# Input loads on two queues, one-word edge scatter, and logit weights formed by GpSimd and ScalarE

### Which function is being tuned?

```python
N, E, D, H, C = (1250, 20000, 768, 4, 192)
xn = layernorm(x)
x1 = relu(xn @ W_ah + b_ah)
for W, a_src, a_dst, b in 3 layers:
    h = (x1 @ W).reshape(N, H, C)
    as_n, ad_n = (h * a_src).sum(-1), (h * a_dst).sum(-1)
    e = leaky_relu(as_n[src] + ad_n[dst], 0.2)      # and one loop per node
    alpha = softmax of e over the edges of each dst
    out = relu(segment_sum(alpha * h[src], dst) + b)
x = x + relu(concat(outs) @ W_out + b_out)
x = x + moe(layernorm(x))                           # 8 experts, top 2, capacity
```

### What was edited?

x is loaded by the GpSimd queue, four tiles before and six after GpSimd's constants; W_ah is the first load of the SyncE queue, and the layers' biases follow the first layer's W. The first projection starts after four transposed tiles instead of six. The two ends of an edge are packed as two f16 in one 32-bit word, so that `place` has two operations instead of three, and TensorE one matmul of 400 columns instead of two of 200. The logit weights leave VectorE: GpSimd multiplies 768 elements of W by the row a at a time, 36 times, into two buffers, and ScalarE sums the four heads of a product with four activations, after the count store of groups 0 to 35.

```diff
 # SyncE
-            for t in range(NT):
-                sp.dma_start(X[:, t, :], x[t * T:(t + 1) * T, :]).then_inc(s_x[t], 16)
             sp.dma_start(W[0][:, :, :], W_ah.rearrange("(k p) n -> p k n", p=P)).then_inc(s_wah, 16)
...
+            for t in range(NT):
+                sp.wait_ge(s_x[t], 16)
+            sp.wait_ge(s_wah, 16)
             for l in range(LAYERS):
...
 # GpSimd
             g.dma_start(dstI[:, :], dst.rearrange("(p t) -> p t", p=T)).then_inc(s_edges, 16)
+            for t in range(X_EARLY):
+                g.dma_start(X[:, t, :], x[t * T:(t + 1) * T, :]).then_inc(s_x[t], 16)
...
+            for t in range(X_EARLY, NT):
+                g.dma_start(X[:, t, :], x[t * T:(t + 1) * T, :]).then_inc(s_x[t], 16)
             link(g.memset(mhalf[:, :], -0.5))
...
             g.memset(CTf, 0).then_inc(s_ctz, 1)
+
+            g.wait_ge(s_oh, 1)
+            for n in range(2 * LAYERS * KT):
+                l, k, sd = n // (2 * KT), n // 2 % KT, n % 2
+                if n % (2 * KT) == 0:
+                    g.wait_ge(s_wt if l == 2 else s_w[(l + 1) % 2], 16)
+                    g.wait_ge(s_aB, 32 * (l + 1))
+                if n >= 2:
+                    g.wait_ge(s_wu, n - 1)
+                Wk = Wt if l == 2 else W[(l + 1) % 2]
+                g.tensor_tensor(wprod[:, n % 2, :], Wk[:, k, :], aB[:, sd, :], ALU.mult).then_inc(s_wp, 1)
 # TensorE
-            permuted, transposed = 0, 6
-            for t in range(transposed):
+            permuted = 0
+            for t in range(X_EARLY):
                 xn_transposes(t)
...
-                            for i in range(2):
-                                mp = pe.matmul(PS[:, 4 + i, 0:ST], pick[n % RING][:, i, :], put[n % RING][:, :],
-                                               start=(n == 0), stop=(n == ET - 1))
-                            mp.then_inc(s_perm, 1)
+                            pe.matmul(PS[:, 4, 0:2 * ST], pick[n % RING][:, :], put_ends[n % RING],
+                                      start=(n == 0), stop=(n == ET - 1)).then_inc(s_perm, 1)
 # ScalarE
+            def logit_weights(n):
+                l, k, sd = n // (2 * KT), n // 2 % KT, n % 2
+                act.wait_ge(s_wp, n + 1)
+                if n >= 1:
+                    act.wait_ge(s_wu, n)
+                for h in range(HEADS):
+                    col = l * 2 * HEADS + sd * HEADS + h
+                    ins = act.activation(wjunk[:, h, :], wprod[:, n % 2, h * C:(h + 1) * C], ACT.Copy,
+                                         accum_out=wa[:, k, col:col + 1])
+                ins.then_inc(s_wu, 1)
+                if n % (2 * KT) == 2 * KT - 1:
+                    act.wait_ge(s_wu, n + 1)
+                    act.sem_inc(s_wa, 1)
...
             for i in range(COUNT_H):
-                count_store(2 * i)
-                h_store(H_FIRST + i)
-                count_store(2 * i + 1)
+                for g in (2 * i, 2 * i + 1):
+                    count_store(g)
+                    if g < 2 * LAYERS * KT:
+                        logit_weights(g)
+                    if g == 2 * i:
+                        h_store(H_FIRST + i)
 # VectorE
-                for i, end in enumerate((local1, other1)):
-                    v.tensor_scalar(pick[q][:, i, :], iota1[0:T, 0:P], slot1[:, ds(t, 1)], end[:, ds(t, 1)],
-                                    ALU.is_equal, ALU.mult)
-                v.tensor_scalar(put[q][:, :], iota1[0:T, 0:ST], tile1[:, ds(t, 1)], None,
-                                ALU.is_equal).then_inc(s_pick, 1)
+                v.tensor_scalar(pick[q][:, :], iota1[0:T, 0:P], slot1[:, ds(t, 1)], None, ALU.is_equal)
+                v.tensor_scalar(put[q][:, :], iota1[0:T, 0:ST], tile1[:, ds(t, 1)], ends_word[:, ds(t, 1)],
+                                ALU.is_equal, ALU.mult).then_inc(s_pick, 1)
...
-            for seg in range(NG // 4):
-                with v.Fori(seg * 2, seg * 2 + 2) as i:
-                    onehots(1, i * 2 + 1)
-                    add_counts(0, i * 2)
-                    onehots(0, i * 2 + 2)
-                    add_counts(1, i * 2 + 1)
-                while len(pending) > 2 * LAYERS * KT * (NG // 4 - 1 - seg) // (NG // 4):
-                    logit_weights(*pending.pop(0))
+            with v.Fori(0, NG // 2 - 1) as i:
+                onehots(1, i * 2 + 1)
+                add_counts(0, i * 2)
+                onehots(0, i * 2 + 2)
+                add_counts(1, i * 2 + 1)
```

More of the change, by code:

```diff
@@ L176, in gnn_moe @@
         region("region_c",
-               [("aB", [P, 2, D], F32), ("wa", [P, KT, 2 * HEADS_ALL], F32), ("wjunk", [P, 2, C], F32),
+               [("aB", [P, 2, D], F32), ("wa", [P, KT, 2 * HEADS_ALL], F32), ("wjunk", [P, HEADS, C], BF16),
                 ("one_row", [T, ET], F16), ("local1", [T, ET], F32), ("other1", [T, ET], F32), ("slot1", [T, ET], F32),
+                ("ends", [T, ET, 2], F16),
                 ("tile1", [T, ET], F32), ("cols", [T, 8, NT], F32), ("gbF", [1, NG], F32), ("gbI", [1, NG], I32),
@@ L188, in gnn_moe @@
                    ("posI", [T, 3, ET], I32)]
-                  + [(f"pick{i}", [T, 2, P], F16) for i in range(RING)] + [(f"put{i}", [T, ST], F16) for i in range(RING)],
+                  + [(f"pick{i}", [T, P], F16) for i in range(RING)] + [(f"put{i}", [T, ST], F32) for i in range(RING)],
                   [(f"oh_src{i}", [P, T], F16) for i in range(2 * GROUP)]
-                  + [(f"oh_dst{i}", [P, CW], F16) for i in range(2 * GROUP)]))],
+                  + [(f"oh_dst{i}", [P, CW], F16) for i in range(2 * GROUP)]
+                  + [("wprod", [P, 2, D], F32)]))],
                [("tt0", [T, N], F32), ("tt1", [T, N], F32), ("ex0", [T, N], F32), ("ex1", [T, N], F32),
@@ L212, in gnn_moe @@
         pick, put = ([tensors[f"{k}{i}"] for i in range(RING)] for k in ("pick", "put"))
+        ends = tensors["ends"]
+        ends_word = ends[:, :, :].rearrange("p t i -> p (t i)").bitcast(F32)
+        put_ends = [q[:, :].bitcast(F16) for q in put]
         oh_src, oh_dst = ([tensors[f"{k}{i}"] for i in range(2 * GROUP)] for k in ("oh_src", "oh_dst"))
-        (aB, wa, wjunk, sumx, nmean, sumsq, ve, mhalf, rstd, sjunk, srcI, dstI, key, other1, bucket, local1, inb, cum,
+        (aB, wa, wprod, wjunk, sumx, nmean, sumsq, ve, mhalf, rstd, sjunk, srcI, dstI, key, other1, bucket, local1, inb, cum,
          one_row, tot16, cols, colsI, tmpj, pos, posI, slot1, tile1, gbF, gbI, sorted_, UVr, den, rs) = (
-            tensors[k] for k in ("aB", "wa", "wjunk", "sumx", "nmean", "sumsq", "ve", "mhalf", "rstd", "sjunk", "srcI",
+            tensors[k] for k in ("aB", "wa", "wprod", "wjunk", "sumx", "nmean", "sumsq", "ve", "mhalf", "rstd", "sjunk", "srcI",
                                  "dstI", "key", "other1", "bucket", "local1", "inb", "cum", "one_row", "tot16", "cols",
@@ L254, in gnn_moe @@
         s_wt = sem("w2_for_logits_loaded")
+        s_bl = sem("layer_biases_loaded")
         s_hd = sems("h_written", 4)
@@ L261, in gnn_moe @@
             "x1_banks", "x1T_stored"))
-        s_h, s_he, s_wj, s_wa, s_lr, s_lre, s_lc = (sem(n) for n in (
-            "h_banks", "h_evacuated", "logit_weight_column", "wa_ready", "logit_row_banks", "logit_rows_stored",
+        s_h, s_he, s_wp, s_wu, s_wa, s_lr, s_lre, s_lc = (sem(n) for n in (
+            "h_banks", "h_evacuated", "logit_weight_products", "logit_weight_products_summed", "wa_ready", "logit_row_banks", "logit_rows_stored",
             "logit_columns"))
@@ L302, in gnn_moe @@
         ROUTED = NT - 2
-        X_LAG = 4
+        X_LAG = 2
+        X_EARLY = 4
+        X_PLACED = 7
+        X_AFTER_PLACE = {1: 7, 3: 8, 11: 9}
+        X_STORED = NT - X_LAG - X_EARLY
         PERM_FROM, PERM = 2, 10
@@ L321, in _ @@
         def _(sp):
-            for t in range(NT):
-                sp.dma_start(X[:, t, :], x[t * T:(t + 1) * T, :]).then_inc(s_x[t], 16)
             sp.dma_start(W[0][:, :, :], W_ah.rearrange("(k p) n -> p k n", p=P)).then_inc(s_wah, 16)
             sp.dma_start(b_ahT[:, :], b_ah.rearrange("(k p) -> p k", p=P)).then_inc(s_small, 16)
-            for l in range(LAYERS):
-                sp.dma_start(blT[:, l * KT:(l + 1) * KT],
-                             bl[l].rearrange("(k p) -> p k", p=P)).then_inc(s_small, 16)
+            for t in range(NT):
+                sp.wait_ge(s_x[t], 16)
+            sp.wait_ge(s_wah, 16)
             for l in range(LAYERS):
@@ L339, in _ @@
                 sp.dma_start(W[b][:, :, :], Wl[l].rearrange("(k p) n -> p k n", p=P)).then_inc(s_w[b], 16)
+                if l == 0:
+                    for i in range(LAYERS):
+                        sp.dma_start(blT[:, i * KT:(i + 1) * KT],
+                                     bl[i].rearrange("(k p) -> p k", p=P)).then_inc(s_bl, 16)
                 if l == 1:
@@ L542, in _ @@
                             mm.then_inc(s_x1, 1)
-                        if u < 3 and k % 2 and transposed < NT:
-                            xn_transposes(transposed)
```

(56 more changed lines are left out.)

### What did one profiled run look like?

One profiled execution on the slowest core, in us unless ns is written; L12 is line 12 of the kernel. 1 busy time (PEld: TensorE's weight loads), 2 busy tenths in 40 slices (PEclk: granted clock), 3 DMA queues, 4 the chain that ended last, 5 costly groups with the idle time before them and its releaser, 6 DMA issues.

```text
span 1489.8 us, 20048 instructions
## 1 busy us (share of the span) xinstructions
PE 1307.8 (88%) x7017; PEld 1097.1 (74%) x7017; DVE 1098.4 (74%) x2456; ACT 506.9 (34%) x799; POOL 82.7 (6%) x90
## 2 busy tenths in 40 slices
PE   2799999999899979999999999999999967999900
PEld 1455666666455549999988999989999967999900
DVE  5699899999689799999998889865344464544323
ACT  6200233333111115454545554562111114554400
POOL 2300000000000000000000000000000002111041
PEclk9999999999999999999999999999999978999955
DMA  5300004021032431223231824124333327666255
GB/s 149 108 1 0 16 22 170 26 78 49 13 109 88 147 97 42 65 76 121 74 122 42 306 70 141 67 85 113 94 94 86 91 87 200 223 201 208 78 160 181
DMA packets 100008, 152.77 MB, mean 103 GB/s; under 512 B 36804, under 2 KB 66836, under 8 KB 99920
## 3 DMA queue, kind: packets, MB, share of 16 engines
q1 hardware_dynamic: 71548, 113.75, 24.8%
q10 hardware_dynamic: 18420, 20.74, 4.4%
q0 software_dynamic: 9952, 17.11, 4.1%
HBM read 111.35 MB, written 40.18 MB: 102 GB/s over the span
## 4 chain that ended last, share of the span: by engine, by line
PE 45%; DVE 19%; DMA 4%; issue 4%; POOL 2%; ACT 1%; POOLq 0%; DVEq 0%; ACTq 0%
PE PS L656 16%; PE PS L731 13%; DVE junk L1189 9%; DVE pr L1232 4%; PE PS L765 3%; PE PS L767 3%; PE PS L766 3%; DVE tt L1224 3%; POOL gg L503 2%; DMA gg<-expert_rows,rowI 1%; DMA asB<-logit_rows 1%; PE PS L759 1%; PE PS L642 1%; DMA expert_rows<-ye 1%; PE PS L603 1%
## 5 line engine op out<-in xcount | busy, mean ns | idle before, releaser
L656 PE MATMUL PS<-hs,pr 125*125 125x193 f32 x2400 | 406.6, 330 | 21.4 <-DVE pr L1232 15.3
L656 PEld LDWEIGHTS PS<-hs,pr 125*125 125x125 f32 x2400 | 394.2, 189 | 31.1 <-issue 16.1
L563 PE MATMUL PS<-W,x1T 128*125 128x384 f32 x720 | 257.1, 485 | 1.1 <-ACT hsbuf L843 0.6
L886 ACT ACTIVATE ex<-tt,as 125x1250 f32<-125x1250 f32 x120 | 158.0, 1344 | 117.7 <-DVE tt L1224 117.7
L1232 DVE SCALAR_TENSOR_TENSOR pr<-ex,CT 125x1250 f32<-125x1250 f32 x120 | 174.4, 1454 | 15.7 <-ACT ex L886 11.9
L1224 DVE SCALAR_TENSOR_TENSOR tt<-uB,as,vB 125x1250 f32<-125x1250 f32 x120 | 181.3, 1512 | 0.0
L563 PEld LDWEIGHTS PS<-W,x1T 128*125 128x125 f32 x720 | 133.2, 187 | 64.2 <-ACT hsbuf L843 1.2
L1189 DVE CUSTOM_DVE_ANT_0 junk<-asB,NEG 125x1250 bf16<-125x1250 f32 x120 | 168.3, 1453 | 12.6 <-DMA asB<-logit_rows 12.4
L580 PE MATMUL PS<-oh_dst,oh_src 128*125 128x417 f16 x600 | 131.9, 341 | 13.2 <-DVE oh_dst L1138 13.2
L580 PEld LDWEIGHTS PS<-oh_dst,oh_src 128*125 128x125 f16 x600 | 80.8, 136 | 77.5 <-issue 25.1
L539 PE MATMUL PS<-xnT,W 128*128 128x417 f32 (+1 forms) x216 | 95.9, 532 | 15.1 <-DMA W<-in_L_gnn_W_ah_dram 15.1
(11 more groups left out here) (196 smaller groups left out, 1761.3 us busy)
## 6 DMA issues: line engine op xcount, KB each, us to landing
W1s<-in_L_ffn_W_dram SPq DMA_DIRECT2D x8, 1536.0 KB, 8.5
h_rows<-hsbuf ACTq DMA_DIRECT2D x60, 187.5 KB
hs<-h_rows SPq DMA_DIRECT2D x12, 937.5 KB
emb_t<-embT SPq DMA_DIRECT2D x6, 1875.0 KB, 13.4
EBs<-emb_t SPq DMA_DIRECT2D x60, 187.5 KB, 3.9
expert_rows<-ye ACTq DMA_DIRECT2D x24, 375.0 KB
asB<-logit_rows SPq DMA_DIRECT2D x12, 625.0 KB, 5.1
uB<-uv_rows SPq DMA_DIRECT2D x12, 625.0 KB
```

The lines of the kernel that those rows point to most:

```text
L563: mm = pe.matmul(PS[0:T, 6 + i % 2, 0:HALF], x1T[:, k, t * T:(t + 1) * T], W[b][:, k, c * HALF:(c + 1) * HALF], start=(k == 0), stop=(k == ...
L656: mm = pe.matmul(PS[0:T, b, r * 256:r * 256 + CP], pr[u % DEPTH][:, dt * T:(dt + 1) * T], hs[head % 2][:, st, :], start=(st == 0 and r == ...
L886: act.activation(ex[u % DEPTH][:, :], tt[u % DEPTH][:, :], ACT.Exp, bias=as2[:, u:u + 1]).then_inc(s_ex, 1)
```

### What were the times without the change?

| what | us |
|---|---|
| time, median of 3 runs (lowest to highest) | 1487.02 (1483.14 to 1490.19) |
| span of the profiled execution | 1489.8 |
| 58.5 to 159.0 us (placing): PE busy, DVE busy | 100.50, 100.46 of 100.50 |
| 162.9 to 385.0 us (count): PE, DVE, ACT, POOL busy | 207.66, 202.92, 73.59, 0.00 of 222.10 |
| DVE operations of `logit_weights` in the count: 144 multiply-sums, 144 accumulator reads | 41.1 + 11.9 |
| PE, DVE, ACT, POOL busy over the whole span | 1307.8, 1098.4, 506.9, 82.7 |

### What happened to the run time?

Slower: a run takes 0.88% more time than it did.

The changed kernel takes 1499.56 us in the median (1498.31 to 1503.79, four runs), a ratio of 1.0088 to the kernel before, with a 95% interval of 1.0069 to 1.0108: 0.9% slower, some 13 us against the 1486.45 us of the kernel before, timed again in 22 runs. The profiled execution has a span of 1498.4 us.

The account below looks back on a forecast made before the run. It took loads, then TensorE, to bound the start, and TensorE and VectorE together the count. 8 us less before the count and 4 more in it gave 1483 us, range 1463 to 1508; faster 0.39, within 0.5% 0.29, slower 0.32.

Parts of the forecast that it names:

- VectorE's time for a pair of groups: In the count, GpSimd products raise VectorE's 6.0 us a pair to about 9.0, 0.85 over TensorE's pace: 15 us more.
- the gain before the count: Start, placing and clearing of the counts together were to make the kernel 8 us faster ahead of the count.
- the stop at the change of layer: In the count, the second layer's W is asked for late and takes 11.5 us; ScalarE stands still: 4 us more.
- The 15 us for taking the logit weights away: In the count, 12 pairs of groups fall from 9.39 us with logit weights to 8.15 without: 15 us less.
- The 1.7 us for a product: GpSimd product length estimated from the skill's 4497 ns for 2048 elements; by it the sum would be 1497 us.
- The prediction's way to slower: The strongest way to slower: GpSimd products of 2 us and a start at 42 us, giving 1507 us.
- The start: First projection on TensorE, with x and W_ah on two queues: at 36 us instead of 45.16, 9 us less.
- The placing: From 58.5 to 159 us, VectorE drops one of three placing operations, TensorE half the permuting instructions: 4 us less.
- The clearing of the counts: GpSimd's clearing of 10.52 us now falls among the placings and holds up VectorE: 5 us more.

### Why was the prediction wrong?

It expected 1483 us, some 4 us faster, and the kernel became 13 us slower; the time lies inside the range, on the other side of the old one. Every mechanism that it named is in the trace; what failed were the sizes of three terms: VectorE's time for a pair of groups, the gain before the count, and the stop at the change of layer.

**The main cause.** The kernel is slower because GpSimd's 36 products hold up VectorE's one-hot operations. With the products alone left out (ScalarE then sums W itself) the kernel took 1476.9 us instead of 1499.56, and from the first to the 49th count store 204.7 us instead of 227.2. With the logit weights put back on VectorE it took 1486.09, as before. In the changed kernel VectorE loses 49.9 us to these holds, more than the 42 us for which the logit weights had occupied it, and it loses them within 36 groups instead of 48. Most pairs of these groups take 9.50 us at VectorE's pace instead of 8.15 at TensorE's.

**VectorE's time for a pair.** This is the term that turned the sign. The prediction put it at 9.0 us: 6.0 us of VectorE's own work and two products at 1.3 us each, with 0.2 us for each handover. That is 0.85 us over TensorE's pace, 15 us in 18 pairs. Measured, a pair takes 9.50 us, 1.35 us over; by the same working that is 24 us, and the run without products took 22.7 us less. Most of the missing half microsecond is VectorE's own work, which is 6.39 us back to back: the 6.0 came from taking 53.0 us of durations that overlap off VectorE's busy time. The holds were sized nearly right: a held operation takes 1.80 us instead of 0.25, so a product costs VectorE 1.55 us where 1.5 had been taken, and 6.39 + 2 x 1.55 = 9.49. That is partly luck, since a product lasts 1.96 us on average (70.7 us in 36) and not 1.3. A clearing's price was no bound for a product of two inputs. The 15 us for taking the logit weights away were right: without the products the pairs do fall to 8.15 us.

The 1.7 us for a product that the Trainium skill's price gives (GPSIMD Engine Reference, Elementwise — side-by-side cycle accounting, whose row is an addition of 2048 elements; an estimate) came nearer to its length; the trace has 1.81 to 2.51 us. That the sum by it, 1497 us, lies close to the measured time is luck: it charges 14 us more to the products, while about 9 of the missing 17 lie in the pairs, 5 in the start and up to 4 in the stop. The prediction's way to slower, products of 2 us and a start at 42 us, was also added up short: 0.7 us more for each of 36 products and 6 us at the start make 1514 us, not 1507.

**The stop at the change of layer.** Expected at 4 us, it measured 8.2 us of TensorE's time. The products of the second layer need a W that is asked for only when the first layer's weights are done. ScalarE waits for such a product, in its order, before its next count store, and with ScalarE stands the count. With that W loaded earlier the kernel was 5.9 us faster. Before the change the same load, asked for at 239.74 us, ended no wait: it hid behind the groups between two sets of logit weights.

**The start.** Expected 9 us earlier, it came 17.2 us earlier, with W_ah asked for at 0.81 us instead of 20.52. But of that 2.7 us were left when the count began, where 8 had been expected; the next two paragraphs say where the rest went.

**The placing.** Expected 4 us shorter through fewer TensorE instructions. In the total nothing is left of it: TensorE's busy time was 113.45 us before and 113.34 after, at a mean granted clock of 1.00 and 0.93 of full speed. But at a granted clock of 1.00 five placings with their six projection matmuls took 2.96 us instead of 3.13, some 5 us in 160 placings (an estimate). Twelve transposes of tiles that moved into the stretch used up 2.1 us of it (5.5 us busy for 3.4), and passes at a lower clock behind TensorE's waits took more: behind the longest one two projection matmuls took 1.60 and 1.42 us at a granted clock of 0.50 (66.8 to 70.0 us), and 0.86 later at 1.00.

**The clearing of the counts.** Expected to cost 5 us, it was the larger part of a stop of 13.4 us. The placings are in VectorE's order behind the last normalisation. That one waited 6.2 us for its rstd, since ScalarE had stood 7.05 us before an x1 store ahead of that tile's statistics, and then 10.3 us for the clearing, which GpSimd starts as soon as that rstd is out. The eight placings formed ahead of it were used up by then. With the clearing on VectorE the next stage began 6.2 us earlier although the start was 3.2 us later, so the clearing cost some 9 us, an estimate.

**The sum.** The prediction had 8 us less before the count and 4 more in it. Measured, TensorE begins the count stage 2.7 us earlier, and from there to the last addition to CT it takes 16.0 us longer (224.9 us before, 240.9 after). The terms make about 17: 24 for the holds and 8 for the stop, less 15 for the work taken away. With 9.50 us for a pair the prediction's own sum would have been 1492 us, slower and not faster.

### What carries over to other kernels?

Work taken off VectorE and given to GpSimd is not free while VectorE runs operations that GpSimd holds up: count most of a GpSimd instruction's length on both engines (here 1.55 of 1.90 us), and look in the trace for an operation of VectorE that is several times its usual length and ends with one of GpSimd. What moving work off an engine frees is read from start to start: durations that overlap add up to more (here 53.0 us for 42), and what is left is then taken for too little. Before moving work to another engine, ask what that engine must then wait for in its order, here a load that had been far from every critical wait. And an earlier start is worth only what the engines behind it can use: here a stop of 13.4 us took most of 17.2 back.

### What did the runs show of the hardware?

- In these traces a tensor-by-scalar operation of VectorE stood while GpSimd cleared memory or multiplied: 0.68 became 10.96 us beside a clearing of 10.52, and 0.25 became 1.80 beside a product of 1.90. It also goes the other way: products that began beside an addition of two memory operands on VectorE took 2.51 us. The addition itself kept its 0.80. The Trainium skill (SBUF — State Buffer, Who interferes with whom) says of VectorE's two-port modes, which it says such an operation can enter: whoever issues first has the shared ports for the whole instruction and the other fully blocks. The traces agree on the blocking, with these numbers. Who came first they do not settle: the held normalisation is recorded 0.03 us ahead of the clearing (55.36, 55.39), and the held product 0.05 us ahead of the addition (172.52, 172.57).
- The same clearing took 10.48 us on VectorE and 10.52 us on GpSimd.
- x on GpSimd's queue beside W_ah on SyncE's: 238 GB/s on average in the first 40 us, in which the first layer's W is loaded too; one queue for x and W_ah had moved 139 GB/s in the first 46 us, and SyncE had taken 19.66 us to issue the ten loads of x. What the second queue alone is worth is not shown, since the order of the loads changed with it.
- While TensorE stood for 13.4 us the granted clock fell: it was 0.53 of full speed from 56 to 67 us, 0.50 from 66.8 to 70 (the lower of its two levels) and 1.00 from 74 us on, so that part of the stop was paid again in slower passes.
